# Expert blocks: weight loads issued two blocks earlier, the square moved to VectorE, its high half taken from the relu on ScalarE, GpSimd left with the gathers

**Profiler page.** The page is one execution under the profiler, slowest core; times in us unless marked ns, Lnnn a source line. Parts: engine busy times, 40 slices in busy tenths (PEclk is TensorE's granted clock), DMA queues, the critical chain, the costliest instruction groups (busy, mean ns, idle before and its releaser), DMA issues. The chain is left out here.

```text
span 801.5 us, 11452 instructions; the slowest of 8 cores (792.7 to 801.5 us)
## 1 busy us (share of the span) xinstructions
PE 583.9 (73%) x4397; PEld 359.6 (45%) x4397; DVE 477.9 (60%) x709; ACT 338.4 (42%) x448; POOL 342.4 (43%) x255
## 2 busy tenths in 40 slices
PE   0599318887869788787599898987259071878996
PEld 0476216565546555554245454544037040443443
DVE  5555933676645445544023997886489774786422
ACT  2533024666655546554043444447250140225672
POOL 1144043556546455643421589998334830110000
PEclk9789758999998999999799999997659685999998
DMA  7691042888887888883550355444097156010000
GB/s 227 172 311 68 1 136 68 269 252 269 258 276 244 225 261 256 276 265 125 110 197 1 102 173 167 137 132 131 1 296 256 39 76 88 0 55 2 3 2 29
DMA packets 46445, 119.30 MB, mean 149 GB/s; under 512 B 7184, under 2 KB 10896, under 8 KB 42000
## 3 DMA queue, kind: packets, MB, share of 16 engines
q1 hardware_dynamic: 37424, 89.12, 33.7%
q0 software_dynamic: 8960, 29.37, 16.1%
HBM read 97.46 MB, written 20.48 MB: 147 GB/s over the span
## 5 line engine op out<-in xcount | busy, mean ns | idle before, releaser
L639 POOL TENSOR_TENSOR ex_square<-ex_relu 128x512 f32<-128x512 f32 x32 | 79.1, 2472 | 113.0 <-ACT ex_relu L671 113.0
L714 DVE SCALAR_TENSOR_TENSOR ex_wl<-m_ex_stage,ex_wh 128x2048 f16<-128x2048 f32 x32 | 74.2, 2318 | 61.6 <-ACT ex_wh L659 61.4
L59 PE MATMUL bank<-ex_xT,ex_wh 128*128 128x256 f16 x256 | 75.7, 296 | 45.3 <-DVE ex_wl L714 45.1
L630 POOL DMA_INDIRECT ex_xg<-rows_scratch,m_tokens x64 | 65.6, 1025 | 40.1 <-POOLq L228 26.4
L659 ACT ACTIVATE ex_wh<-m_ex_stage 128x2048 f16<-128x2048 f32 x32 | 61.1, 1910 | 47.6 <-DMA m_ex_stage<-in_WE 28.6
L61 PE MATMUL bank<-ex_xT,ex_wl 128*128 128x256 f16 x256 | 75.7, 296 | 0.0
L60 PE MATMUL bank<-ex_xT,ex_wh 128*128 128x256 f16 x256 | 75.7, 296 | 0.0
L931 POOL DMA_INDIRECT la_parts<-y_scratch,m_slots x48 | 60.9, 1268 | 12.6 <-issue 12.1
L1611 DVE TENSOR_REDUCE m_mx<-bank 128x1 f32<-128x512 f32 (+2 forms) x96 | 48.0, 552 | 15.4 <-PE bank L1713 12.1
L725 DVE TENSOR_TENSOR ex_hl<-ex_square,ex_hh 128x512 f16<-128x512 f32 x32 | 22.1, 692 | 55.6 <-ACT ex_hh L678 55.6
L768 PE MATMUL bank<-m_ident,ex_xg 128*128 128x128 f16 x512 | 35.7, 225 | 23.3 <-DMA ex_xg<-rows_scratch,m_tokens 23.3
(11 more groups left out here) (282 smaller groups left out, 1546.1 us busy)
## 6 DMA issues: line engine op xcount, KB each, us to landing
m_ex_stage<-in_WE SPq DMA_DIRECT2D x34, 1024.0 KB, 8.3
y_scratch<-ex_y SPq DMA_DIRECT2D x32, 512.0 KB, 6.1
la_side<-in_w1T SPq DMA_DIRECT2D x8, 512.0 KB, 6.9
la_side<-in_w2T SPq DMA_DIRECT2D x8, 512.0 KB, 6.5
m_stage<-in_w1T SPq DMA_DIRECT2D x4, 1024.0 KB, 14.7
m_stage<-in_w2T SPq DMA_DIRECT2D x4, 1024.0 KB, 15.8
m_x<-in_x SPq DMA_DIRECT2D x8, 256.0 KB, 6.4
rows_scratch<-ln_xt SPq DMA_DIRECT2D x8, 256.0 KB, 2.2
```

What stands on the lines that cost most here:

```text
L59: pe.matmul(out, w_hi, x_hi, start=start, stop=False, **kw)
L630: pool.indirect_dma_start(xg[:, t % XR, :], None, m.rows_dram, bass.IndirectOffsetOnAxis(ap=m.tokens[:, at:at + 1], axis=0)).then_inc(gath ...
L639: pool.tensor_tensor(square[:, i % 2, :], relu[:, i % 2, :], relu[:, i % 2, :], ALU.mult).then_inc(squared, 1)
L714: dve.scalar_tensor_tensor(wl[:, i % WR, :], stage[:, i % SR, :], WS, wh[:, i % WR, :], ALU.mult, ALU.subtract).then_inc(w_lo, 1)
```

**Old kernel.**

- median of 3 runs: 802.35 us
- the profiled execution: 803.25 us, span of its slowest core 801.5 us
- squares of the 32 expert blocks on GpSimd: first starts at 128.7 us, last at 374.6 us
- TensorE, busy over the span: 583.9 us (73%)
- VectorE / ScalarE / GpSimd: 477.9 (60%) / 338.4 (42%) / 342.4 us (43%)
- weights of a block: 1024 KB, median 8.3 us from issue to landing
- results of a block: 512 KB, median 6.1 us from issue to landing
- square on GpSimd, 128x512 f32: 2472 ns mean, 1034 ns the shortest
- low half of the square on VectorE, 128x512: 692 ns mean
- split of a block's weights: 1910 ns on ScalarE, 2318 ns on VectorE

**Task.**

```python
def _L0_ffn_ref(hidden_tensor, Wr, br, W1, W2, Ws1, Ws2):
    xf = hidden_tensor.reshape(-1, C)              # D = 512, hidden width M = 256, E = 32 experts
    idx, w = _route(xf, Wr, br)                    # 6 of 32 experts for each token, and their weights
    gate = jnp.zeros((T, E)).at[jnp.arange(T)[:, None], idx].add(w)
    def step(acc, ew):
        w1, w2, g = ew
        h = jnp.square(jax.nn.relu(xf @ w1.T)) @ w2.T
        return (acc + g[:, None] * h, None)
    acc, _ = jax.lax.scan(step, jnp.zeros_like(xf), (W1, W2, gate.T))
    shared = jnp.square(jax.nn.relu(hidden_tensor @ Ws1.T)) @ Ws2.T
    return shared + acc
```

**Modification.**

- SyncE loads blocks 3 and 4 ahead of its loop, and then block i+5 where it loaded block i+3. The ring still has three buffers, so a load still waits until the block that held its buffer is split; only its place ahead of stores changes.
- The square is computed on VectorE in place of GpSimd; GpSimd only gathers.
- ScalarE computes the square's high half from the relu (`Square`, float16 out) and no longer reads the square; it waits for the relu in place of the square.
- ScalarE splits the weights of block i+2 before it evacuates that block's rows, and does the attention's side work before the relu.
- VectorE splits before it does its side work.

```diff
         AHEAD, WR, SR = 4, 3, m.ex_ring
+        EARLIER = 2
...
+            if not further:
+                for i in range(SR, SR + EARLIER):
+                    load(i)
             for i in range(n):
-                if not further and i + SR < n:
-                    load(i + SR)
+                if not further and i + SR + EARLIER < n:
+                    load(i + SR + EARLIER)
...
-            def square_of(i):
-                pool.wait_ge(relu_done, i + 1)
-                if i >= 2:
-                    pool.wait_ge(hi_done, i - 1)
-                    pool.wait_ge(lo_done, i - 1)
-                pool.tensor_tensor(square[:, i % 2, :], relu[:, i % 2, :], relu[:, i % 2, :], ALU.mult).then_inc(squared, 1)
...
             for i in range(n):
-                square_of(i)
...
                     act.wait_ge(squared, i - 1)
+                    act.wait_ge(hi_done, i - 1)
...
             def high(i):
-                act.wait_ge(squared, i + 1)
+                act.wait_ge(relu_done, i + 1)
...
-                act.activation(hh[:, i % 2, :], square[:, i % 2, :], ACT.Copy).then_inc(hi_done, 1)
+                act.activation(hh[:, i % 2, :], relu[:, i % 2, :], ACT.Square).then_inc(hi_done, 1)
...
                 if i + 2 < n:
+                    split(i + 2)
                     evacuate(i + 2)
-                    split(i + 2)
+                if i in beside:
+                    side_high(beside[i])
                 if i + 1 < n:
                     relu_of(i + 1)
-                    if i in beside:
-                        side_high(beside[i])
                     high(i + 1)
...
+            def square_of(i):
+                dve.wait_ge(relu_done, i + 1)
+                dve.tensor_tensor(square[:, i % 2, :], relu[:, i % 2, :], relu[:, i % 2, :], ALU.mult).then_inc(squared, 1)
+
             def low(i):
                 dve.wait_ge(hi_done, i + 1)
+                dve.wait_ge(squared, i + 1)
...
                 if i + 2 < n:
                     evacuate(i + 2)
+                    split(i + 2)
                 if i - 1 in beside:
-
                     side_low(beside[i - 1])
-                if i + 2 < n:
-                    split(i + 2)
                 if i + 1 < n:
+                    square_of(i + 1)
                     low(i + 1)
                 results(i)
```

More of the change, by code:

```diff
@@ L742, in _ @@
             evacuate(1)
+            square_of(0)
             low(0)
```

**Outcome.** The kernel now needs 1.7% less time.

The changed kernel takes 792.3 us (median of 10 runs) beside 803.9 us of the kernel before (10 runs). The ratio is 0.983, 95% interval 0.979 to 0.986: 1.7% faster, 14 us by that ratio (11.6 us between the medians), where 775 us was forecast, 27 us less.

A forecast was written before the change was run, and what follows sets the result against it. A loop through late loads bounds the expert stage at 7.93 us a block; once cut, TensorE or transfers bind, at 7.05 us expected. 31 x 0.88 = 27 us less gives 775 us, 8 times in 10 between 761 and 790.

The forecast's parts named there:

- The loop through the load sets the block: Expert stage: a load behind a store, landing, split, relu, square, results; two periods of about 8.8 us hold one round.
- The change cuts the loop twice: Expert stage: loads issued nearly three blocks before use hide the landing; ScalarE's 73.7 us of waiting for GpSimd's square go.
- What that square cost: GpSimd's square in the expert stage: 2.5 us in the chain, replaced by some 0.7 us on VectorE.
- VectorE has room for the square: Expert stage: with the square, VectorE has about 5.1 us of work a block, under TensorE's 6.3.
- Transfers bind next, at a DMA share of about 0.94: Expert stage: 2.1 MB a block bind next, the DMA share rising from 0.85 to about 0.94.
- At that share the block takes 7.05 us: Expert stage: a block falls from 7.93 to 7.05 us; 316 GB/s with engines full would give 6.6 us.
- TensorE needs 6.3 us a block: Expert stage: TensorE, busy 31.75 of 40 us, has about 6.3 us of work a block, a possible next bound.
- The way to a slower kernel: Expert stage: transfers stay at 269 GB/s and busier TensorE gets a lower clock; 807 us; chance of slower 0.06.
- The 5 us put on it: Expert stage: if TensorE's 205 us of work grew by an eighth, the stage would end some 5 us later than now.
- The range: Whole kernel: 8 times in 10 between 761 and 790 us, around 775 us.

**Why the prediction was half right.**

**The main cause.** The kernel became faster because the weight loads no longer stand behind a store that waits for results: with that part alone it took 793.9 us beside 809.8, 0.983 of the kernel before, and the full change takes 0.983 too. It gained only half of what was forecast because the transfers then fill the DMA engines (share 0.95) at 274 GB/s: with 0.5 of 2.1 MB a block left out and the work of TensorE, VectorE and ScalarE kept, the expert stage fell from 230 to 186 us (gathers left out) or 194 us (half of each load).

- *The loop through the load sets the block* (a load stands behind a store, which waits for results that need an earlier load). Right. TensorE's 45.1 us of waiting for split weights fell to 1.3 us, and moving the loads was enough for the gain.
- *The change cuts the loop twice, the second time by taking GpSimd's square out of the chain.* This step failed too. With the engines' part alone (square on VectorE, high half on ScalarE, new orders) and the loads late, the kernel took 811.8 us beside 809.8, 1.004. ScalarE stopped waiting for the square and waited 94 us for weights in place of 29, with its copy of the turned rows (the evacuation) now behind that wait. With the loads early, the engines' part brought 5 us of stage in the profiled runs (235.3 to 230.2 us), but the ratios, 0.9833 and 0.9827, do not tell the two apart. What that square cost was read rightly as a duration, 2.5 us, but alone it took 1.03 us; the rest it lost beside VectorE's split of the weights (last section).
- *VectorE has room for the square.* Right: 112 of 160 us busy, the square 0.69 us each.
- *Transfers bind next, at a DMA share of about 0.94.* Right: 0.95.
- *At that share the block takes 7.05 us.* This is the step that failed, a term mis-sized. It took the bytes moved for a full share, 316 GB/s in one stretch of one core, as fixed. That rate was 308 over 160 us and all cores before, and 288 with the engines full; 274 GB/s in place of some 297. The block takes 7.43 us. The difference, 31 times 0.38, is 12 us of the 27 forecast; 15 us of stage was gained. The sum itself is rough as well: with 274 GB/s, 2.1 MB a block gives 7.7 us and a gain of only 8 us, as not all bytes are moved within the stage (on the slowest core 27 of the 32 loads were issued in it), so two errors in part cancel. Weights, results and gathers each took longer to land, 13.9, 11.8 and 10.7 us in place of 8.3, 6.1 and 5.6.
- *TensorE needs 6.3 us a block.* Somewhat high: where the transfers left it alone, without the gathers, it needed 5.99 us, at clock 1.00. It was not what bound.
- *The way to a slower kernel: transfers that do not get beyond 269 GB/s, and a lower clock for a busier TensorE.* The first half came in part: the rate rose by 5% only, to 274. The second did not: busy 98% of the stretch in the run with half of each load it had 1.00, while with gaps, in the changed kernel, it had 0.94. The 5 us put on it do not follow from its own figures either: an eighth more of 205 us is 26 us of work.
- *The new wait in the trace is a symptom.* ScalarE's 73 us for the result buffer is the longest new wait of an engine on the way to TensorE. With a third buffer it fell to 17 us, 45 us of waiting for weights took its place, and the block stayed at 7.46 us: where the sum of the transfers binds, a relaxed wait moves to the next transfer.
- The range ended at 790 us, 2 us below the measured median: it allowed for too little of what a filled set of DMA engines loses.

That the two halves of the change were summed without asking what each gives alone cost nothing in the total here, since the transfers' limit lay above both. It would have cost much, had the load part been missing.

What sets the rate at 274 GB/s stays open. In 160 to 280 us a MB of loads and stores took 3.03 us of the DMA engines' time in place of 2.51, a MB of gathers 4.8 in place of 5.5, so the price rose in SyncE's queue. The Trainium skill, HBM Reference, section "Specifications (TRN2)", states that two cores share a memory domain and get about 358 GB/s each when both stream. All eight cores stream here, and 274 is below that; no run used fewer cores, so whether the neighbour, the reads mixed with stores, or the size of the pieces costs the rest is not shown.

**What to carry to other kernels.**

Where loads and stores share one in-order queue, look whether a load stands behind a store that waits for results; issuing it when its buffer comes free gave all of 1.7% here, and the change of engines beside it gave nothing that could be measured. Before forecasting a gain from more overlap, sum the bytes of a block: at a DMA share already at 0.85 there is little left, and the rate for a full share fell as the engines filled, here from 308 to 288 GB/s. A high share alone proves nothing: with half of each load it was 0.94 beside a TensorE that had work all the time. And when a new wait appears under full DMA engines, add a buffer or take bytes away before believing it: the buffer moved the wait, the bytes moved the time.

**What the runs showed of the hardware that was not expected.**

- GB/s for a full DMA share is no constant: 308 at a share of 0.845 (before), 288 at 0.95 (after), 282 at 0.95 with the loads alone moved; and, in 160 to 280 us, 319 at 0.82 without the gathers and 270 at 0.94 with half-sized loads.
- TensorE's granted clock did not fall with more work. It stood at 1.00 (2.4 GHz) over 160 us where TensorE was busy 156 and 159 us, and averaged 0.94 in the changed kernel, where gaps broke the work. After one stall of 6.45 us in the changed kernel the granted clock was 0.50 (1.2 GHz) from 248 to 252 us: a block's 16 transposes there took 1.87 us, in place of 1.06 in the kernel before, and 128x256 products followed each other every 0.21 us in place of 0.11. Not every gap does this: in a stretch of 40 us of the kernel before (320 to 360 us) TensorE was busy 31.75 us and had 1.00. What the lower clock costs the whole stage was not measured.
- GpSimd's square of 128x512 took 1.03 to 1.04 us when VectorE was not splitting weights, and 2.66 us in most blocks, where it was. All eight cores of the kernel before have 256 such squares. 240 started during a split of VectorE, and each of these ended 0.9 us after a split's end; the 16 others, the first and the last of each core, took 1.03 to 1.04 us. Two rounds of core 5:

```profile
262.77 2.29 DVE L714 SCALAR_TENSOR_TENSOR ex_wl<-m_ex_stage,ex_wh 128x2048 f16<-128x2048 f32 x1 [3.49 <-ACT ex_wh L659]
263.30 2.66 POOL L639 TENSOR_TENSOR ex_square<-ex_relu 128x512 f32<-128x512 f32 x1 [4.25 <-ACT ex_relu L671]
...
165.40 1.05 POOL L639 TENSOR_TENSOR ex_square<-ex_relu 128x512 f32<-128x512 f32 x1 [2.28 <-ACT ex_relu L671]
165.47 3.13 DVE L714 SCALAR_TENSOR_TENSOR ex_wl<-m_ex_stage,ex_wh 128x2048 f16<-128x2048 f32 x1
```

In the first the split ends at 265.06 us and the square at 265.96. In the second an earlier split ended at 165.55 us, the square ran and ended at 166.45, and the split that had started behind it took 3.13 us in place of 2.29. The Trainium skill, SBUF — State Buffer, section "SBUF: two separate sides", says that VectorE and GpSimd share a pair of ports by an exclusive lock held for a whole instruction. These rows agree: whichever started first ran on, and the other came after it. The square lost 1.6 us in most blocks, so by estimate some 50 of the 73.7 us that ScalarE waited for squares come from VectorE's split beside them; no run moved one of the two by itself.
